# Float32 queries and keys in 32-row groups instead of bf16 planes in an attention score product

### What does this kernel compute?

```python
Q = jnp.einsum('bsh,nhd->bnsd', x, Wq) + bq[None, :, None, :]
K = jnp.einsum('bsh,nhd->bnsd', x, Wk) + bk[None, :, None, :]
V = jnp.einsum('bsh,nhd->bnsd', x, Wv) + bv[None, :, None, :]
qq = jnp.einsum('bnsd,ndq->bnsq', Q, Wc2q) + bc2q[None, :, None, :]
kq = jnp.einsum('bnsd,ndq->bnsq', K, Wc2q) + bc2q[None, :, None, :]
qn = jnp.linalg.norm(qq, axis=-1)
kn = jnp.linalg.norm(kq, axis=-1)
dots = jnp.einsum('bnsq,bntq->bnst', qq, kq)
fid = dots / jnp.maximum(qn[..., :, None] * kn[..., None, :], EPS_COS)
qw = fid * (1.0 + 0.1 * jnp.sin(fid * jnp.pi))
cw = jnp.einsum('bnsd,bntd->bnst', Q, K) / np.sqrt(HD).astype(np.float32)
aw = RATIO * qw + (1.0 - RATIO) * cw
probs = jax.nn.softmax(aw, axis=-1)
heads = jnp.einsum('bnst,bntd->bnsd', probs, V)
```

### What was edited?

Queries and keys are stored as float32 rows, the queries scaled on VectorE first. They are loaded four times over, once into each group of 32 partitions. A score tile is two float32 matmuls over 32 rows, each from its own group of rows and into its own bank: groups 0 and 1 for even tiles, 2 and 3 for odd ones. ScalarE's high and middle planes and VectorE's rests and low planes of queries and keys are gone; the features keep theirs. The projected queries and keys have two buffers instead of one.

```diff
@@ buffers of the first stage
-        feat = take(5 * CH).rearrange("p (f n) -> p f n", f=5)
-        rest = take(5 * CH).rearrange("p (f n) -> p f n", f=5)
-        planes = [take(5 * 3 * CH // 2).bitcast(BF16).rearrange("p (f l n) -> p f l n", f=5, l=3) for _ in range(2)]
+        feat = [take(4 * CH).rearrange("p (f n) -> p f n", f=4) for _ in range(2)]
+        q_scaled = [take(2 * CH).rearrange("p (f n) -> p f n", f=2) for _ in range(2)]
+        unit = take(CH)
+        rest = take(CH)
+        planes = [take(3 * CH // 2).bitcast(BF16).rearrange("p (l n) -> p l n", l=3) for _ in range(2)]
@@ buffers of the attention stage
-        qs = [take(S).bitcast(BF16).rearrange("p (a n) -> p a n", a=2) for _ in range(2)]
-        ks = [take(S).bitcast(BF16).rearrange("p (a n) -> p a n", a=2) for _ in range(2)]
+        qs = [take(S) for _ in range(2)]
+        ks = [take(S) for _ in range(2)]
@@ load of queries and keys
-            q = lambda a, z: q_planes[a:z, bass.ds(gh, 1), :, :].rearrange("l o d n -> l (o d) n")
-            k = lambda l, n: k_planes[l, bass.ds(gh, 1), :, :].rearrange("o d n -> (o d) n").partition_broadcast(n)
-            for dst, src in ((qs[hh][0:96, 0, :], q(0, 3)), (qs[hh][96:128, 0, :], q(0, 1)),
-                             (qs[hh][0:64, 1, :], q(1, 3)), (qs[hh][64:128, 1, :], q(0, 2)),
-                             (ks[hh][0:96, 0, :], k(0, 3)), (ks[hh][96:128, 0, :], k(1, 1)),
-                             (ks[hh][0:64, 1, :], k(1, 2)), (ks[hh][64:128, 1, :], k(2, 2))):
-                sp.dma_start(dst, src).then_inc(c_in[hh], 16)
+            for dst, src in ((qs[hh], q_rows), (ks[hh], k_rows)):
+                sp.dma_start(dst, src[bass.ds(gh, 1), :, :].rearrange("o d n -> (o d) n").partition_broadcast(4)).then_inc(c_in[hh], 16)
@@ store of queries and keys
-                sp.wait_ge(s_lo, now(4, 2 * i + r, 4))
-                for f, dst in enumerate((q_planes, q_planes, k_planes, k_planes)):
-                    d = dst[:, bass.ds(i * H + 4 * (f % 2), 4), :, r * CH:(r + 1) * CH].rearrange("l h d n -> (h d) l n")
-                    sp.dma_start(d, planes[r][:, f]).then_inc(s_st[r], 16)
+                sp.wait_ge(s_feat, now(4, 2 * i + r, 4))
+                sp.wait_ge(s_qs, now(2, 2 * i + r, 2))
+                for dst, src in ((q_rows, q_scaled[r]), (k_rows, feat[r][:, 2:4])):
+                    for f in range(2):
+                        d = dst[bass.ds(i * H + 4 * f, 4), :, r * CH:(r + 1) * CH].rearrange("h d n -> (h d) n")
+                        sp.dma_start(d, src[:, f]).then_inc(s_st[r], 16)
@@ ScalarE, first stage
-                act.wait_ge(s_rest, before(4, n, f + 1))
-                act.activation(feat[:, f, :], bank(2 + f), ACT.Identity, bias=bqk[:, f:f + 1]).then_inc(s_feat, 1)
                 if f == 0:
                     act.wait_ge(s_st[r], 96 * (i + 1))
-                act.wait_ge(s_feat, now(4, n, f + 1))
-                act.activation(planes[r][:, f, 0, :], feat[:, f, :], ACT.Copy,
-                               scale=SCORE_SCALE if f < 2 else 1.0).then_inc(s_hi, 1)
-
-            def mid_act(i, r, f):
-                n = 2 * i + r
-                act.wait_ge(s_rest, now(4, n, f + 1))
-                act.activation(planes[r][:, f, 1, :], rest[:, f, :], ACT.Copy).then_inc(s_mid, 1)
+                act.activation(feat[r][:, f, :], bank(2 + f), ACT.Identity, bias=bqk[:, f:f + 1]).then_inc(s_feat, 1)
@@ VectorE, first stage
+            def scaled_q(i, r, f):
+                dve.wait_ge(s_feat, now(4, 2 * i + r, f + 1))
+                if f == 0:
+                    dve.wait_ge(s_st[r], 96 * (i + 1))
+                dve.tensor_scalar(q_scaled[r][:, f], feat[r][:, f], SCORE_SCALE, None, ALU.mult).then_inc(s_qs, 1)
@@ VectorE's order in a step of the first stage
                 if ahead:
                     for f in range(2):
-                        split(m, 1 - r, f, s_hi, s_mid, s_rest, 4, f + 1)
-                split(n, r, 4, s_hi_f, s_mid_f, s_rest_f, 1, 1)
-                if ahead:
-                    split(m, 1 - r, 2, s_hi, s_mid, s_rest, 4, 3)
-                low(n, r, 4, s_mid_f, s_lo_f, 1, 1)
-                if ahead:
-                    split(m, 1 - r, 3, s_hi, s_mid, s_rest, 4, 4)
-                    for f in range(4):
-                        low(m, 1 - r, f, s_mid, s_lo, 4, f + 1)
+                        scaled_q(*nxt, f)
+                split(n, r)
+                low(n, r)
@@ TensorE, score tile of the exp half
-                    for a in range(2):
-                        for c in range(2):
-                            last = pe.matmul(bank(2 * (u % 2) + c), qs[hh][:, a, st * P:(st + 1) * P],
-                                             ks[hh][:, a, c * 512:(c + 1) * 512], start=(a == 0), stop=(a == 1))
+                    for c in range(2):
+                        rows = slice(HD * (2 * (u % 2) + c), HD * (2 * (u % 2) + c + 1))
+                        last = pe.matmul(bank(2 * (u % 2) + c), qs[hh][rows, st * P:(st + 1) * P],
+                                         ks[hh][rows, c * 512:(c + 1) * 512], start=True, stop=True)
                     last.then_inc(score_made, 1)
```

More of the change, by code:

```diff
@@ L74, in bank @@
             return banks[:, i * 512:(i + n) * 512]
-        q_planes = nc.dram_tensor("q_planes", [3, B * H, HD, S], BF16, kind="Internal").ap()
-        k_planes = nc.dram_tensor("k_planes", [3, B * H, HD, S], BF16, kind="Internal").ap()
+        q_rows = nc.dram_tensor("q_rows", [B * H, HD, S], F32, kind="Internal").ap()
+        k_rows = nc.dram_tensor("k_rows", [B * H, HD, S], F32, kind="Internal").ap()
         fq_planes = nc.dram_tensor("fq_planes", [3, B * H, NQ, S], BF16, kind="Internal").ap()
@@ L352, in build_program @@
         s_fT = sem("s_fT")
-        s_hi = sem("s_hi")
+        s_qs = sem("s_qs")
         s_hi_f = sem("s_hi_f")
-        s_rest = sem("s_rest")
         s_rest_f = sem("s_rest_f")
-        s_mid = sem("s_mid")
         s_mid_f = sem("s_mid_f")
-        s_lo = sem("s_lo")
         s_lo_f = sem("s_lo_f")
@@ L409, in load_c @@
             gh = 2 * g + hh
-            q = lambda a, z: q_planes[a:z, bass.ds(gh, 1), :, :].rearrange("l o d n -> l (o d) n")
-            k = lambda l, n: k_planes[l, bass.ds(gh, 1), :, :].rearrange("o d n -> (o d) n").partition_broadcast(n)
-            for dst, src in ((qs[hh][0:96, 0, :], q(0, 3)), (qs[hh][96:128, 0, :], q(0, 1)),
-                             (qs[hh][0:64, 1, :], q(1, 3)), (qs[hh][64:128, 1, :], q(0, 2)),
-                             (ks[hh][0:96, 0, :], k(0, 3)), (ks[hh][96:128, 0, :], k(1, 1)),
-                             (ks[hh][0:64, 1, :], k(1, 2)), (ks[hh][64:128, 1, :], k(2, 2))):
-                sp.dma_start(dst, src).then_inc(c_in[hh], 16)
-        F_IN, C_IN = 6 * 16, 8 * 16
+            for dst, src in ((qs[hh], q_rows), (ks[hh], k_rows)):
+                sp.dma_start(dst, src[bass.ds(gh, 1), :, :].rearrange("o d n -> (o d) n").partition_broadcast(4)).then_inc(c_in[hh], 16)
+        F_IN, C_IN = 6 * 16, 2 * 16
         @block.sync
@@ L449, in store_features @@
                     d = dst[:, bass.ds(i * H, H), :, r * CH:(r + 1) * CH].rearrange("l h d n -> (h d) l n")
-                    sp.dma_start(d, planes[r][64 * f:64 * f + 64, 4]).then_inc(s_st[r], 16)
+                    sp.dma_start(d, planes[r][64 * f:64 * f + 64]).then_inc(s_st[r], 16)
             def step1_sp(i, r, ahead=True):
@@ L839, in _ @@
             act.wait_ge(s_fscale, 2)
-            for sems, per in (((s_feat, s_hi, s_mid), 4), ((s_feat_f, s_hi_f, s_mid_f), 1)):
-                for one in sems:
-                    act.sem_inc(one, per)
+            for one, per in ((s_feat, 4), (s_feat_f, 1), (s_hi_f, 1), (s_mid_f, 1)):
+                act.sem_inc(one, per)
             act.sem_inc(s_xTs, 2)
@@ L874, in features_act @@
                 act.wait_ge(s_rest_f, before(1, n, 1))
-                act.activation(feat[:, 4, :], bank(1), ACT.Copy, scale=fscale).then_inc(s_feat_f, 1)
+                act.activation(unit, bank(1), ACT.Copy, scale=fscale).then_inc(s_feat_f, 1)
                 act.wait_ge(s_feat_f, now(1, n, 1))
-                act.activation(planes[r][:, 4, 0, :], feat[:, 4, :], ACT.Copy).then_inc(s_hi_f, 1)
+                act.activation(planes[r][:, 0, :], unit, ACT.Copy).then_inc(s_hi_f, 1)
             def mid_features_act(i, r):
                 act.wait_ge(s_rest_f, now(1, 2 * i + r, 1))
-                act.activation(planes[r][:, 4, 1, :], rest[:, 4, :], ACT.Copy).then_inc(s_mid_f, 1)
+                act.activation(planes[r][:, 1, :], rest, ACT.Copy).then_inc(s_mid_f, 1)
             def step1_act(i, r, ahead=True):
@@ L895, in step1_act @@
                     feat_act(*nxt, 3)
-                    for f in range(4):
-                        mid_act(*nxt, f)
             xT_act(0, 0)
@@ L902, in _ @@
                 feat_act(0, 0, f)
-            for f in range(4):
-                mid_act(0, 0, f)
             with act.Fori(0, B - 1) as b:
```

(16 more changed lines are left out.)

### Where does the old version spend its time?

The page is one execution under the profiler, slowest core; times in us unless marked ns, Lnnn a source line. Parts: engine busy times, 40 slices in busy tenths (PEclk is TensorE's granted clock), DMA queues, the critical chain, the costliest instruction groups (busy, mean ns, idle before and its releaser), DMA issues.

```text
span 2415.8 us, 29944 instructions
## 1 busy us (share of the span) xinstructions
PE 1878.9 (78%) x8851; PEld 1093.2 (45%) x8851; DVE 1500.2 (62%) x2732; ACT 1079.1 (45%) x1500; POOL 326.7 (14%) x255
## 2 busy tenths in 40 slices
PE   7957889988988999897699999648888857488800
PEld 5632444444444444445365565324636444254500
DVE  4767788888888888883577676345756462111144
ACT  3637788888888888882211111123141401011100
POOL 0000000000000000001112111023234342200064
PEclk9987999999999999998899999869897967599955
DMA  4544211111111111114301101000010000224147
GB/s 129 162 131 123 75 62 58 57 56 57 57 53 56 55 58 53 59 42 112 105 10 52 43 9 35 26 0 18 18 35 35 15 33 23 70 87 130 52 116 101
DMA packets 173600, 149.02 MB, mean 62 GB/s; under 512 B 88618, under 2 KB 142755, under 8 KB 173032
## 3 DMA queue, kind: packets, MB, share of 16 engines
q1 hardware_dynamic: 166728, 135.66, 18.3%
q0 software_dynamic: 6144, 12.61, 3.0%
q10 hardware_dynamic: 672, 0.07, 0.0%
HBM read 99.00 MB, written 49.28 MB: 61 GB/s over the span
## 4 chain that ended last, share of the span: by engine, by line
PE 36%; issue 23%; DVE 17%; ACT 10%; POOL 7%; SPq 3%; DMA 2%; DVEq 1%; ACTq 0%; POOLq 0%
PE banks L1825 7%; DVE arena L1312 5%; PE banks L1769 5%; PE banks L2148 5%; ACT arena L940 4%; PE banks L2008 4%; PE banks L1783 3%; PE banks L2155 2%; POOL arena L821 2%; ACT arena L918 2%; DVE arena L1374 2%; POOL x_by_expert L740 2%; PE banks L2084 1%; PE banks L1709 1%; SPq L416 1%
## 5 line engine op out<-in xcount | busy, mean ns | idle before, releaser
L1312 DVE SCALAR_TENSOR_TENSOR arena<-arena,banks 128x1024 f32<-128x1024 f32 x256 | 309.4, 1216 | 108.0 <-ACT arena L940 101.8
L1328 DVE CUSTOM_DVE_ANT_0 arena<-arena,banks 128x1024 f32<-128x1024 f32 x256 | 307.3, 1214 | 52.6 <-PE banks L1825 52.6
L950 ACT ACTIVATE arena<-arena 128x1024 f32<-128x1024 f32 x256 | 293.5, 1146 | 52.7 <-DVE arena L1328 51.5
L940 ACT ACTIVATE arena<-banks 128x1024 f32<-128x1024 f32 x256 | 260.6, 1024 | 98.5 <-PE banks L1806 84.3
L1769 PE MATMUL banks<-arena 128*128 128x128 f32 x2048 | 275.4, 278 | 19.3 <-ACT arena L918 19.2
L1769 PEld LDWEIGHTS banks<-arena 128*128 128x128 f32 x2048 | 235.8, 143 | 104.9 <-issue 79.6
L1825 PE MATMUL banks<-arena 128*128 128x512 bf16 x1024 | 263.7, 383 | 17.4 <-DVE arena L1312 9.2
L2008 PE MATMUL banks<-arena 128*128 128x512 f32 x448 | 209.0, 628 | 28.0 <-DVE arena L1586 10.1
L1806 PE MATMUL banks<-arena 128*128 128x512 bf16 x512 | 163.0, 408 | 66.3 <-DVE arena L1312 48.7
L1279 DVE COPY arena<-banks 128x512 f32<-128x512 f32 x256 | 174.4, 681 | 8.5 <-PE banks L1769 8.5
L1941 PE MATMUL banks<-arena 128*128 128x512 f32 x384 | 172.3, 600 | 3.4 <-ACT arena L1010 3.4
(11 more groups left out here) (221 smaller groups left out, 2662.8 us busy)
## 6 DMA issues: line engine op xcount, KB each, us to landing
arena<-in_L_attn_x SPq DMA_DIRECT2D x16, 512.0 KB, 5.0
arena<-q_planes SPq DMA_DIRECT2D x64, 128.0 KB
arena<-k_planes SPq DMA_DIRECT2D x64, 128.0 KB
q_planes<-arena SPq DMA_DIRECT2D x16, 384.0 KB, 2.9
k_planes<-arena SPq DMA_DIRECT2D x16, 384.0 KB, 4.4
arena<-q_planes SPq DMA_DIRECT2D x32, 192.0 KB
arena<-k_planes SPq DMA_DIRECT2D x32, 192.0 KB
arena<-fq_planes SPq DMA_DIRECT2D x96, 48.0 KB
```

Source lines behind the costliest of these rows:

```text
L940: act.activation(sn[u % 2], bank(2 * (u % 2), 2), ACT.Sin, scale=SIN_SCALE).then_inc(sin_made, 1)
L950: act.activation(logits[:, u, :], logits[:, u, :], ACT.Exp, scale=-1.0, bias=nmax[:, u:u + 1], accum_out=rsum[:, u:u + 1]).then_inc(exp_ma ...
L1312: dve.scalar_tensor_tensor(out=logits[:, u, :], in0=sn[u % 2], scalar=10.0, in1=bank(2 * (u % 2), 2), op0=ALU.add, op1=ALU.mult).then_inc( ...
L1328: dve.tensor_tensor_reduce(out=logits[:, u, :], in0=logits[:, u, :], in1=bank(2 * (u % 2), 2), scale=1.0, scalar=3.0e38, op0=ALU.add, op1= ...
```

### How long did it take before?

| | |
|---|---|
| median of 3 runs | 2422.29 us (2421.46 to 2425.91) |
| span of the profiled execution | 2415.8 us |
| TensorE busy | 1878.9 us (78%) |
| VectorE busy | 1500.2 us (62%) |
| ScalarE busy | 1079.1 us (45%) |
| first stage | about 0 to 171 us of the span |
| attention stage | about 175 to 1111 us |
| score matmuls of the exp half, L1825 | 1024, 263.7 us busy, 383 ns each |
| SCALAR_TENSOR_TENSOR of the sine half, L1312 | 256, 309.4 us busy |
| add and minimum of the exp half, L1328 | 256, 307.3 us busy |

### Did it help?

Slower: a run takes 1.3% more time than it did.

The changed kernel takes 2454.05 us (2451.92 to 2457.28, four runs) beside 2422.78 us of the kernel before on the same chip: ratio 1.0132, 95% interval 1.0118 to 1.0147, so 31 us slower. The forecast was 2433 us.

What follows compares the result with a forecast made beforehand. TensorE was taken to set the pace in the projection stage and to pay for the score tiles in attention, partly hidden by waits. Sum: 2422 - 6 (projection) + 17 (score tiles) = 2433 us, range 2411 to 2505.

Steps and rivals of the forecast that it cites:

- the new score tiles at +17 us: Attention stage: 256 score tiles cost 33 us more on TensorE, half counted as reaching the end, +17 us.
- The row groups overlap: Score tiles, attention stage: two row groups run side by side, as four column groups do, 0.90 to 1.05 us a tile.
- The two rivals of the forecast, 1.35 and 1.80 us a tile: Score tiles: second pass holds up next group (about +70 us), or nothing overlaps (about +200 us); together some 20%.
- The cost of a tile, 0.13 us: Attention stage: each float32 score tile takes about 0.13 us more than now, 256 x 0.13 = 33 us on TensorE.
- Half of it reaches the end: Attention stage: waits between VectorE and TensorE absorb part of the 33 us; half counted, +17 us.
- The projection stage gains 6 us: Projection stage: without query and key splits, most of TensorE's 0.7 us wait goes in eight steps, about 6 us gained.

### Why was the prediction wrong?

The forecast was slower by 11 us; the change is slower by 31 us (2454.05 against 2422.78 us). The forecast put the new score tiles at +17 us; they cost 41 us: with whole-array bf16 scores and all else of the change the kernel took 2413.07 us.

**The main cause.** The score tiles moved into 32-row groups, and between them stand turns (transposes of probabilities) on the whole array. TensorE loads the weights for the next matmuls ahead as long as both blocks use the whole array, and here not over the border to or from the groups: in the changed kernel such a load starts at most 0.03 us ahead of its matmul, where between two whole-array blocks of before it started 0.21 us ahead. With float32 kept and the rows put back to 128 (one matmul a tile, half of the columns left out, two passes as before), the kernel took 2420.55 us: 33.5 of the 41.0 us that the new score tile costs are gone. A turn of unchanged instructions took 0.87 us beside whole-array scores and 1.02 us beside row groups, in float32 and in bf16.

**The row groups overlap: right.** The forecast read from four column groups, which did eight float32 passes in 1.00 us, that groups work side by side. The two row groups start 6 to 7 ns apart, and with the second group taken out the slot (from the start of a block to the start of the next) was 1.05 us instead of 1.06. The Trainium skill, page "TensorE: Matmul & The Clock Gate", section "Measured speedup vs the span model", counts about 4 ns of issue for each further tile; the trace has the starts 6 to 7 ns apart. The two rivals of the forecast, 1.35 and 1.80 us a tile, did not happen.

**The cost of a tile, 0.13 us: mis-sized, the step that failed.** It was taken as the difference of the slots 1.00 us (column groups) and 0.87 us (score tile). The slot of the new tile is 1.06 us, so +0.19 us, and a turn between two of them takes another +0.15 us, which the forecast did not have at all. An exp half is the 16 score tiles of a pair of heads with their turns and value products; for 16 tiles and 8 turns that is at most 16 x 0.19 + 8 x 0.15 = 4.2 us on TensorE, where the forecast had 16 x 0.13 = 2.1 us. It is an upper bound, as not every place pays: a tile ahead of the column groups went from 0.97 to 1.06 us only, and where two score tiles in different row groups follow each other, the first took 0.80 us. The slot of a block is not enough to price a move into another shape of the array: its neighbours pay too. The trace before already showed a border. A score tile of four bf16 matmuls took 0.96 us between a turn and the column groups (687.66 to 688.62 us) and 0.87 us ahead of a turn:

```profile
687.66 1.03 PE L1825 MATMUL banks<-arena 128*128 128x512 bf16 x4
688.62 1.07 PE L1783 MATMUL banks<-arena 128*32 128x512 f32 x8
```

The same page of the Trainium skill, section "The mechanism", says that TensorE pulls a weight load ahead of running matmuls where its row group does not conflict or where it goes to the background weight buffer, and further down that a load overlaps running matmuls only where the row group differs. The trace agrees with the first for one whole-array block behind another, where the load was issued 0.21 us ahead, and differs from the second there. Whole-array loads behind row-group matmuls waited, which agrees with the second.

**Half of it reaches the end: too low, if anything.** A quiet exp half (at full clock throughout) is 32.02 - 29.72 = 2.3 us longer. That is 55% of the upper bound of 4.2 us. TensorE's busy time in these two halves grew by 30.54 - 27.84 = 2.7 us, and that would make it 85%; short waits inside the blocks count as busy there, so the true share lies between the two.

**The projection stage gains 6 us: about right, by another sum.** The wait of 0.70 us ahead of the values is gone, but part of it came back ahead of the feature turn (0.79 to 1.20 us); a step takes 16.79 instead of 17.42 us, 0.6 us less. The attention stage's first cosines are at 178.2 us instead of 182.9, 4.7 us earlier.

**A gain that the forecast did not have.** Before, TensorE stood still for 6.50 us behind the first exp half, until feature planes had landed. In the two profiled kernels with eight loads of bf16 planes a head this wait stands (6.50 and 7.79 us), in the four with two loads of float32 rows a head it does not; no run puts the loads alone back. With all of the change but the score tile the kernel took 2413.07 us against 2423.49, 10 us less, and its trace has 3.1 us of that in the first stage and 6.9 us in the first exp half. So part of the miss on the tile is hidden in the total: 24 us too little on the tile, and some 4 us too little on the gains.

**How the 31 us add up.** The two profiled executions are further apart than the medians, 2455.5 - 2415.8 = 39.7 us. The attention stage starts 4.7 us earlier. The exp halves together take 518.2 instead of 477.6 us, +40.6: +32 in the fourteen between the first and the last, -3.3 in the first (31.99 instead of 35.25 us), +3.6 in the last, and +8 us because five of them hold a stretch of 3.4 us at half clock (1.2 instead of 2.4 GHz), which makes them 33.6 instead of 32.0 us (the last holds one too). Before, such stretches fell into sine halves, which took 27.5 instead of 26.2 us with one; the sine halves together take 429.1 instead of 431.0 us. All behind the last scores, which the change leaves alone, took 1329.8 against 1324.0 us; the four other profiled kernels had 1327.0 to 1328.8 us there, so most of these 5.8 us is the spread of executions.

**What stays open.** Why the half-clock stretches fall where they do: in the attention stage they are twelve and 41 us after, nine and 34 us before, each in one profiled execution. With float32 scores over the whole array no exp half behind the first held one, so about 8 of the 33.5 us that this kernel gained back can be the clock and not the border itself. Of the 7.5 us that two float32 passes over the whole array cost more than four bf16 matmuls, the trace shows 0.09 us on each tile behind column groups (0.96 instead of 0.87 us); the rest was not taken apart.

### What carries over to other kernels?

Price a move to row or column groups by the slots of the block and of its neighbours: each border between groups and the whole array cost 0.1 to 0.2 us of weight load in the open here, which is large beside a block of 0.9 us and small beside one of several. If the blocks on both sides must use the whole array, full-array matmuls can be better than groups, as long as the passes take no longer. Here that holds for the bf16 planes, at 0.87 us a tile; float32 over the whole array, which took 0.86 us for half of the columns, would by estimate take 1.7 us for all of them. Savings at other places, 10 us here in the first stage and in a wait for loads, can't pay for 0.2 us on each of 256 tiles in the stage that TensorE bounds.

### What did the hardware show?

- Two row groups of float32 matmuls start within 7 ns of each other, in each of their two passes; a tile with one group alone takes 1.05 us and one with two 1.06 us.
- A weight load across the border between 32-row groups and the whole array started at most 0.03 us ahead of its matmul; between two whole-array blocks it started 0.21 us ahead. Eight unchanged transposes took 1.02 instead of 0.87 us.
- With one 32-row group in use for the scores, the granted clock was 0.75 in the attention stage, with TensorE busy 94% of the time, and the kernel took 2636.96 us. With two groups side by side, in tiles of the same length, the clock was 0.97, TensorE busy 91%, and the kernel took 2454.05 us. The clock was low in the exp halves, which use the group (0.62 in one of them), and not in the sine halves (0.96).
